# Attention with one stationary for both parts of g, row sums on GpSimd, the exponential in PSUM, maxima a fixed lead ahead; a down filter with 64 zero columns

## The chip, the core and the metric

One core of one Trainium2 chip runs the whole program. The metric is the device time of one execution in microseconds, from the first to the last instruction and what lies around it. The time before is 6588.67 us, the median of three runs (6586.02 to 6589.44).

## What is computed

Eight images of 128 channels x 64 x 64 pixels (4096 pixels) go through four layers. The change touches the first and the third.

```python
def _L0_conv_ref(x, w_theta, w_phi, w_g, w_last):
    xf = x.reshape(B, C, H * W)                       # B 8, C 128, H * W 4096
    theta = jnp.einsum('kc,bcn->bkn', w_theta, xf)    # 64 channels each
    phi = jnp.einsum('kc,bcn->bkn', w_phi, xf)
    g = jnp.einsum('kc,bcn->bkn', w_g, xf)
    attn = jax.nn.softmax(jnp.einsum('bkn,bkm->bnm', theta, phi), axis=-1)
    y = jnp.einsum('bnm,bkm->bkn', attn, g)
    out = jnp.einsum('ck,bkn->bcn', w_last, y).reshape(B, C, H, W)
    return out + x
```

The second layer is a dilated convolution with Fourier transforms. The third is a 3 x 3 convolution, upsampling by 2 with a 12-tap filter along each axis, a leaky ReLU, and the same filter with downsampling. Its last pass, down along the rows, is the other place the change touches. The fourth layer is a linear attention.

## The kernel before, in words

The images are done one after another in a hardware loop; each engine has its own instruction stream and the order is written out by hand, with a semaphore for each step. Within an image come `prep`, the attention blocks, and the layers `conv1` to `mlp`.

**Precision.** Float32 values are split into a rounded part (float32r, name ending in H) and the remainder (L), and products are summed over the parts. A float32r matmul is one instruction record in the trace; a plain float32 matmul (outputs, back, rows, the filter) is two records.

**Attention.** Queries are taken in 8 blocks of 512 columns (`j`), keys in 32 tiles of 128 (`i`, the step). For each block the row maximum over all keys is found first, by a pass of rough scores: `maxpass` (L312) writes psA, VectorE's `maximum` (L937) reduces it. After 32 of these, `maxima` (L942 to L947) makes the block's maximum and splits it; TensorE's `rows` (L319) turns it into two rows, and ScalarE's `row` (L712) writes these into ThL, so that the scores come out with the maximum subtracted. While block j is worked on, the maxima of block j + 1 are found: `max_steps` spreads 32 of them over steps 1 to 25.

One step, before, by engine:

- TensorE: the two score matmuls of step i + 3 (L324, L325) into one of two psS banks, once the exponential has freed the bank; one or two `maxpass`; then three product matmuls into psY: gH by PH (L368), gL by PH (L369), gH by PL (L370). gH carries a column of ones (and gL of zeros), so row 64 of psY is the softmax's denominator.
- ScalarE: exponential of psS into P in SBUF (L731), then a rounded copy P to PH (L740).
- VectorE: PL = P - PH (L976), then one or two `maximum`.
- GpSimd: nothing in the attention; in `prep` it casts PhS into PhA (L1264), and clears the edges of the next layer's padded images (L1247).

In the next block's steps the finished block is completed: at step 3 ScalarE saves psY to Y (L723), at 5 TensorE multiplies by w_last (`outputs`, L332, four matmuls of 129 columns into psZ and psQ), at 7 VectorE divides by the denominator (`scaled`, L960 and L964), at 9 TensorE transposes (`back`, L339), at 11 VectorE adds to the image (`add`, L970). `rows` is at step 27. The last block has no maxima of a successor; ScalarE and VectorE make the padded input of the next layer there, seven pieces (`padded1`, L718 and L954). The last block's own completion lies in `conv1` (L387), between its rows of matmuls.

**Filter.** `down_rows` (L602) has Z (69 x 128 columns) as the stationary and the 64 columns of dnm moving, two accumulating float32 matmuls for each of 64 image rows, in eight groups `p` of 16 matmuls (32 records). Groups 0 to 2 come first; the other five are interleaved in `keys_values` with `tokens` (L613) and `product` (L621) of the fourth layer.

## Time and profile before

| | us |
|---|---|
| three runs | 6588.67, 6586.02, 6589.44 |
| the profiled execution's own time | 6585.78 |
| its span, first to last instruction | 6583.9 |
| TensorE (PE) busy | 6281.3 (95%) |
| VectorE (DVE) busy | 4316.1 (66%) |
| ScalarE (ACT) busy | 3928.1 (60%) |
| GpSimd (POOL) busy | 673.6 (10%) |

The mean granted TensorE clock is 0.952 of full speed. A matmul's duration in the trace runs until its last result is written, so neighbours overlap and the sums of busy time say less than the distance between two starts; the same holds, less strongly, for VectorE and ScalarE. PEld is the load of the stationary operand. The eight images repeat the same pattern, attention first.

### The profile page before, as it was taken

The page shows a single profiled execution, that of the slowest core. Times are in us where ns is not written, and L with a number is a line of the kernel's source. Part 1 is how long each engine was busy: PE and PEld are TensorE (multiplying, and loading weights), DVE is VectorE, ACT ScalarE, POOL GpSimd, SP SyncE. Part 2 cuts the span into 40 slices and gives each one's busy share as a digit, 9 for nine tenths or more (in the row PEclk, how much of TensorE's full clock was granted, in tenths as well). Part 3 has the DMA queues.
Part 4 walks back from the last instruction along what each step waited for, and adds up shares of the span by engine and source line. Part 5 has one row for each costly group of instructions (what it writes and reads, how often), then busy time and mean ns, then how long its engine had stood idle before and what let it go on. Part 6 is the DMA issues. An engine that isn't in the chain of part 4 may idle for free.

```text
span 6583.9 us, 120957 instructions
## 1 busy us (share of the span) xinstructions
PE 6281.3 (95%) x38136; PEld 4808.4 (73%) x38136; DVE 4316.1 (66%) x8507; ACT 3928.1 (60%) x7171; POOL 673.6 (10%) x1348
## 2 busy tenths in 40 slices
PE   8999999999999999999999999999999999999999
PEld 5678956778567885678856788567885678866788
DVE  7863678636786467864578545785458854588545
ACT  5874368743687436864368643686436864368643
POOL 0010200102001020010200102001120011200111
PEclk9999899998999989999899998999989999899998
DMA  0000000000000000000000000000000000000000
GB/s 26 1 1 1 0 27 1 1 1 0 27 1 1 1 0 27 1 1 1 0 27 1 1 1 3 24 1 1 1 10 17 1 1 1 16 11 1 1 1 13
DMA packets 22691, 41.89 MB, mean 6 GB/s; under 512 B 3949, under 2 KB 5559, under 8 KB 22199
## 3 DMA queue, kind: packets, MB, share of 16 engines
q1 hardware_dynamic: 22199, 35.65, 1.7%
q8 instruction: 270, 4.42, 0.3%
q14 instruction: 222, 1.82, 0.1%
HBM read 18.86 MB, written 16.78 MB: 5 GB/s over the span
## 4 chain that ended last, share of the span: by engine, by line
PE 83%; DVE 8%; issue 4%; ACT 4%; DMA 1%; SPq 0%; DVEq 0%; ACTq 0%; POOL 0%; POOLq 0%
PE bank L312 7%; PE bank L324 7%; PE bank L325 7%; PE bank L368 7%; PE bank L494 7%; PE bank L370 7%; PE bank L369 7%; PE bank L602 5%; PE bank L387 4%; PE bank L574 4%; DVE mx L937 3%; PE bank L613 2%; PE bank L554 2%; PE bank L564 1%; PE bank L399 1%
## 5 line engine op out<-in xcount | busy, mean ns | idle before, releaser
L976 DVE TENSOR_TENSOR PL<-P,PH 128x512 fp32r<-128x512 f32 x2048 | 1395.9, 684 | 320.6 <-ACT PH L740 318.6
L937 DVE TENSOR_REDUCE mx<-bank 128x1 f32<-128x512 f32 x2048 | 1362.3, 686 | 141.8 <-PE bank L312 86.9
L731 ACT ACTIVATE P<-bank 128x512 f32<-128x512 f32 x2048 | 1219.1, 595 | 367.5 <-PE bank L325 264.5
L740 ACT ACTIVATE PH<-P 128x512 fp32r<-128x512 f32 x2048 | 1293.9, 632 | 61.2
L312 PE MATMUL bank<-PhS,ThH 128*128 128x512 f32 x2048 | 787.1, 417 | 41.6 <-DVE PhS L926 28.2
L324 PE MATMUL bank<-ThH,PhS 128*128 128x512 f32 x2048 | 820.2, 401 | 6.6 <-ACT ThL L712 6.2
L325 PE MATMUL bank<-ThL,PhA 66*128 66x512 f32 x2048 | 819.6, 400 | 0.0
L368 PE MATMUL bank<-PH,gH 128*65 128x512 f32 x2048 | 814.3, 398 | 3.9 <-DVE PL L976 3.9
L370 PE MATMUL bank<-PL,gH 128*65 128x512 f32 x2048 | 809.0, 395 | 0.0
L369 PE MATMUL bank<-PH,gL 128*65 128x512 f32 x2048 | 808.4, 395 | 0.0
L312 PEld LDWEIGHTS bank<-PhS,ThH 128*128 128x128 f32 x2048 | 386.4, 191 | 244.4 <-DVE mx L937 167.9
L324 PEld LDWEIGHTS bank<-ThH,PhS 128*128 128x128 f32 x2048 | 389.8, 190 | 226.3 <-ACT P L731 26.7
L325 PEld LDWEIGHTS bank<-ThL,PhA 66*128 66x128 f32 x2048 | 390.7, 191 | 86.5
L370 PEld LDWEIGHTS bank<-PL,gH 128*65 128x65 f32 x2048 | 278.2, 136 | 196.8 <-issue 2.6
L369 PEld LDWEIGHTS bank<-PH,gL 128*65 128x65 f32 x2048 | 279.9, 137 | 188.8 <-issue 3.0
L841 ACT ACTIVATE S1H<-bank 66x276 fp32r<-66x276 f32 x512 | 203.5, 398 | 277.4 <-PE bank L556 277.4
L368 PEld LDWEIGHTS bank<-PH,gH 128*65 128x65 f32 x2048 | 282.2, 138 | 104.3 <-DVE PL L976 14.8
L574 PE MATMUL bank<-dnw_sb,Yt 128*69 128x64 f32 x4096 | 344.7, 227 | 4.5 <-DVE Yt L1115 4.5
L1273 POOL MEMSET Fc<- 64x4096 f32 x8 | 28.1, 3515 | 3092.7 <-PE bank L387 3092.7
L602 PE MATMUL bank<-dnm_sb,Z 69*128 69x64 f32 x2048 | 326.2, 337 | 4.1 <-DVE Z L1120 4.1
L602 PEld LDWEIGHTS bank<-dnm_sb,Z 69*128 69x128 f32 x2048 | 321.9, 252 | 5.9 <-DVE Z L1120 5.2
L574 PEld LDWEIGHTS bank<-dnw_sb,Yt 128*69 128x69 f32 x4096 | 310.4, 142 | 15.8 <-DVE Yt L1115 5.7
(233 smaller groups left out, 10729.9 us busy)
## 6 DMA issues: line engine op xcount, KB each, us to landing
X_sb<-x SPq DMA_DIRECT2D x64, 256.0 KB, 3.8
out<-oo SPq DMA_DIRECT2D x64, 256.0 KB, 2.9
w<-w SPq DMA_DIRECT2D x1, 576.0 KB
w<-w SPq DMA_DIRECT2D x1, 288.0 KB
wkv<-wkv SPq DMA_DIRECT2D x1, 128.0 KB
ident_sb<-ident SPq DMA_DIRECT2D x1, 64.0 KB
wth_sb<-wth SPq DMA_DIRECT2D x1, 64.0 KB
wph_sb<-wph SPq DMA_DIRECT2D x1, 64.0 KB
```

What stands on the lines that cost most here:

```text
L312: pe.matmul(psA[s % 2][:, :], ThH[:, j * BW + t * 128:j * BW + (t + 1) * 128], PhS[:, k * BW:(k + 1) * BW], start=True, stop=True).then_in ...
L324: pe.matmul(psS[i % 2][:, :], PhS[:, i * 128:(i + 1) * 128], ThH[:, blk], start=True, stop=False)
L325: pe.matmul(psS[i % 2][:, :], PhA[:, i * 128:(i + 1) * 128], ThL[:, blk], start=False, stop=True).then_inc(s_ready, 1)
L368: pe.matmul(psY[par][0:CB + 1, :], gH[:, i, :], PH[:, i % 4, :], start=i == 0, stop=False)
L369: pe.matmul(psY[par][0:CB + 1, :], gL[:, i, :], PH[:, i % 4, :], start=False, stop=False)
L370: pe.matmul(psY[par][0:CB + 1, :], gH[:, i, :], PL[:, i % 4, :], start=False, stop=i == MC - 1).then_inc(pv_done, 1)
L574: last = pe.matmul(bank[6 + s][0:HK, (c * 2 + h) * W:(c * 2 + h + 1) * W], Yt[:, s, c * HU + h * HK:c * HU + (h + 1) * HK], dnw[:, :], sta ...
L602: last = pe.matmul(bank[p % 2][:, s * H:(s + 1) * H], Z[:, h, 8 * ORDER[p] + s, :], dnm[:, h, :], start=h == 0, stop=h == 1)
L731: act.activation(P[:, i % 4, :], psS[i % 2][:, :], ACT.Exp).then_inc(exp_done, 1)
L740: act.activation(PH[:, i % 4, :], P[:, i % 4, :], ACT.Copy).then_inc(ph_done, 1)
L937: v.reduce_max(mx8[:, t, k:k + 1], psA[s % 2][:, :], AX.X).then_inc(a_used, 1)
L976: v.tensor_tensor(PL[:, i % 4, :], P[:, i % 4, :], PH[:, i % 4, :].bitcast(f32), ALU.subtract).then_inc(pl_done, 1)
```

## The change

- **Products.** gH and gL stand side by side in one tensor gA, after a column of ones: one matmul of gA's columns 1 to 128 by PH gives gH x PH in rows 0 to 63 of psYH and gL x PH in rows 64 to 127. The product by PL (`low`) goes to a second bank psYL, with the ones column in front, one step later. A step has five matmuls.
- **Denominator.** The sum over the keys of PH is formed on GpSimd: 29 adds of 128 x 512 a block (`sums`), two running sums by even and odd steps and one add of both. Two tiles of 32 (DIRECT) are summed by TensorE with a stationary of one column of ones. `outputs` brings the sums together with a third matmul per 128 queries.
- **Exponential in PSUM.** ScalarE writes it back into its psS bank; the rounded copy and VectorE's subtraction read it there. P is gone. psS has three banks, and the scores of step i + 2 wait for the subtraction of step i - 1. PH has six buffers, PL four.
- **Maxima.** One `maxpass` a step, six steps ahead (LEAD), running over the block's end; the first ones of block 1 lie between `prep` and the first block. `rows` is at step 28, ScalarE's `row` at 29.
- **Completion.** ScalarE saves psYH (`save_high`) after the next block's first exponential, VectorE saves psYL (`save_low`) after its first subtraction. `outputs` and `scaled` come in two halves (steps 5 and 9, 7 and 11) with one bank, `back` at 13, `add` at 15; in `conv1` one row later each.
- **GpSimd in prep.** The clearing of the padded images' edges moves from after the eight casts to after the fourth.
- **Filter.** dnm gets 64 more columns of zeros, and all but the last matmul of a group moves 128 columns; the zeros fall on the next row's columns, which the next matmul overwrites.

Left out of the diff below: renamed semaphores, allocations, the prep copies, and VectorE's changed counts.

```diff
-ROW_STEP = 27
-MAX_LAG = 1
+ROW_STEP = 28
+LEAD = 6
-SAVE_STEP, Z_STEP, SCALE_STEP, BACK_STEP, ADD_STEP = 3, 5, 7, 9, 11
+Z_STEPS, SCALE_STEPS, BACK_STEP, ADD_STEP = (5, 9), (7, 11), 13, 15
+NS, NPH, NPL = 3, 6, 4
+DIRECT = (MC // 2 - 1, MC - 1)
+ADDS = MC - 3
+DW = 2 * H
...
-        psS, psA, psY, psZ, psQ = bank[0:2], bank[3:5], (bank[2], bank[5]), bank[6], bank[7]
+        psS, psA, psYH, psYL, psZ = bank[0:NS], bank[3:5], bank[5], bank[6], bank[7]
...
+        def ahead(m):
+            return m // MC + 1, m % MC
...
+            def outputs(g, par, half):
+                if half == 0:
+                    pe.wait_ge(yH_saved, g + 1)
+                    pe.wait_ge(yL_saved, g + 1)
+                    pe.wait_ge(sum_step, (g + 1) * ADDS)
+                    pe.wait_ge(x1_done, g + START)
+                else:
+                    pe.wait_ge(zs_done, 2 * g + 1 + START)
+                for t in range(2):
+                    n = slice((2 * half + t) * 128, (2 * half + t + 1) * 128)
+                    pe.matmul(psZ[:, t * ZW:(t + 1) * ZW], YH[:, n], wlastH[:, :], start=True, stop=False)
+                    pe.matmul(psZ[:, t * ZW:(t + 1) * ZW], YL[0:CB + 1, n], wlastL[:, :], start=False, stop=False)
+                    last = pe.matmul(psZ[:, t * ZW + C:(t + 1) * ZW], sumA[:, par, n], ones2[:, :], start=False, stop=True)
                 last.then_inc(z_ready, 1)
...
+            def low(b, T):
+                j, i = divmod(T, MC)
+                g = b * NB + j
+                if i == 0 and not is_first(j):
+                    pe.wait_ge(yL_saved, g)
+                pe.matmul(psYL[0:CB + 1, :], gA[:, i, 0:CB + 1], PL[:, T % NPL, :], start=i == 0, stop=i == MC - 1).then_inc(pvL_done, 1)
...
+                    T = j * MC + i
+                    if i == ROW_STEP and not is_last(j):
+                        pe.wait_ge(x1_done, g + START)
+                        rows(g + 1)
+                    if T >= 1:
+                        pe.wait_ge(pl_done, g * MC + i)
+                    if i + 2 < MC or not is_last(j):
+                        if i + 2 == MC:
                             pe.wait_ge(row_written, g + 2)
+                        scores(T + 2)
+                    if T >= 1:
+                        low(b, T - 1)
+                    if i in Z_STEPS and not is_first(j):
+                        outputs(g - 1, 1 - par, Z_STEPS.index(i))
                     if i == BACK_STEP and not is_first(j):
                         back(g - 1)
                     if not is_last(j):
+                        to, s = ahead(T + LEAD)
+                        if to < NB:
+                            maxpass(g + (to - j), to, s)
                     pe.wait_ge(ph_done, g * MC + (i + 1))
-                    pe.wait_ge(pl_done, g * MC + (i + 1) + START)
-                    pe.matmul(psY[par][0:CB + 1, :], gH[:, i, :], PH[:, i % 4, :], start=i == 0, stop=False)
-                    pe.matmul(psY[par][0:CB + 1, :], gL[:, i, :], PH[:, i % 4, :], start=False, stop=False)
-                    pe.matmul(psY[par][0:CB + 1, :], gH[:, i, :], PL[:, i % 4, :], start=False, stop=i == MC - 1).then_inc(pv_done, 1)
+                    if i == 0 and not is_first(j):
+                        pe.wait_ge(yH_saved, g)
+                    if i in DIRECT:
+                        pe.matmul(psYL[0:CB + 1, :], onecol[:, :], PH[:, T % NPH, :], start=False, stop=False)
+                    pe.matmul(psYH[:, :], gA[:, i, 1:2 * CB + 1], PH[:, T % NPH, :], start=i == 0, stop=i == MC - 1).then_inc(pvH_done, 1)
...
-                        last = pe.matmul(bank[p % 2][:, s * H:(s + 1) * H], Z[:, h, 8 * ORDER[p] + s, :], dnm[:, h, :], start=h == 0, stop=h == 1)
+                        n = min(DW, BW - s * H)
+                        last = pe.matmul(bank[p % 2][:, s * H:s * H + n], Z[:, h, 8 * ORDER[p] + s, :], dnm[:, h, 0:n], start=h == 0, stop=h == 1)
...
                     act.wait_ge(s_ready, g * MC + (i + 1))
-                    act.wait_ge(pl_done, g * MC + (i - 3) + START)
-                    act.activation(P[:, i % 4, :], psS[i % 2][:, :], ACT.Exp).then_inc(exp_done, 1)
-                    if i == SAVE_STEP and not is_first(j):
-                        save(g - 1, 1 - par)
-                    if i == ROW_STEP + 3 and not is_last(j):
+                    act.activation(psS[T % NS][:, :], psS[T % NS][:, :], ACT.Exp).then_inc(exp_done, 1)
+                    if i == 0 and not is_first(j):
+                        save_high(g - 1, j - 1)
+                    if i == ROW_STEP + 1 and not is_last(j):
                         row(g + 1, columns(j + 1))
...
                     act.wait_ge(exp_done, g * MC + (i + 1))
-                    act.wait_ge(pv_done, g * MC + (i - 3) + START)
-                    act.activation(PH[:, i % 4, :], P[:, i % 4, :], ACT.Copy).then_inc(ph_done, 1)
+                    if T >= NPH and T % 2 == 0:
+                        old, tile = divmod(T - NPH, MC)
+                        act.wait_ge(pvH_done, g * MC + (i - NPH + 2))
+                        act.wait_ge(sum_step, g * ADDS + ((old - j) * ADDS + max(added(tile), added(tile + 1))))
+                    act.activation(PH[:, T % NPH, :], psS[T % NS][:, :], ACT.Copy).then_inc(ph_done, 1)
...
-                    v.tensor_tensor(PL[:, i % 4, :], P[:, i % 4, :], PH[:, i % 4, :].bitcast(f32), ALU.subtract).then_inc(pl_done, 1)
+                    v.tensor_tensor(PL[:, T % NPL, :], psS[T % NS][:, :], PH[:, T % NPH, :].bitcast(f32), ALU.subtract).then_inc(pl_done, 1)
+                    if i == 0 and not is_first(j):
+                        save_low(b, j - 1)
+                    to, s = ahead(T + LEAD - 1)
+                    if to < NB:
+                        maximum(b, to, s)
+                        if s == MC - 1:
+                            maxima(b, j + 1)
+                    if i in SCALE_STEPS and not is_first(j):
+                        scaled(b, j - 1, SCALE_STEPS.index(i))
...
+            def sums(b, j, par):
+                g = b * NB + j
+                for i in range(2, MC):
+                    if i in DIRECT:
+                        continue
+                    T = j * MC + i
+                    to = sumB[:, :] if i % 2 else sumA[:, par, :]
+                    of = PH[:, (T - 2) % NPH, :].bitcast(f32) if i < 4 else to
+                    pool.wait_ge(ph_done, g * MC + (i + 1))
...
+                    pool.tensor_tensor(to, of, PH[:, T % NPH, :].bitcast(f32), ALU.add).then_inc(sum_step, 1)
+                pool.wait_ge(sum_step, g * ADDS + (ADDS - 1))
+                plain(pool)
+                pool.tensor_tensor(sumA[:, par, :], sumA[:, par, :], sumB[:, :], ALU.add).then_inc(sum_step, 1)
...
                     pool.tensor_copy(PhA[0:CB, ck], PhS[0:CB, ck]).then_inc(phA_done, 1)
+                    if k == 3:
+                        for q in range(2):
+                            pool.wait_ge(out_sem[q], b * (NB // 2) * 16 + START)
+                        plain(pool)
+                        zeros((PH1, PL1), DIL, zero1)
+                for j in range(NB):
+                    sums(b, j, j % 2)
...
-    z["dnm"] = dn.reshape(2, HK, H).transpose(1, 0, 2)
+    z["dnm"] = np.concatenate([dn.reshape(2, HK, H).transpose(1, 0, 2), np.zeros((HK, 2, DW - H), np.float32)], 2)
```

## Rows read from the trace of the kernel before

**Rows 1.** Busy time, second image's attention: length, PE, PEld, DVE, ACT, POOL, clock.

```profile
894.00:1269.60 375.60, 373.06 (x1645) 256.39 (x1646) 320.54 (x550) 316.69 (x534) 0.00 (x0) 0.99 0.00 1
```

**Rows 2.** Timeline of TensorE around an outputs: start us, us, engine, line, operation.

```profile
1095.22 0.40 PE L325 MATMUL bank<-ThL,PhA 66*128 66x512 f32 x1
1095.45 1.06 PE L332 MATMUL bank<-wlast_sb,Y 65*128 65x129 f32 x8
...
1096.58 0.40 PE L368 MATMUL bank<-PH,gH 128*65 128x512 f32 x1
```

**Rows 3.** Timeline of ScalarE: the row writes of five blocks, and the last save.

```profile
893.64 0.59 ACT L712 ACTIVATE ThL<-bank 2x512 fp32r<-2x512 f32 x1 [7.14 <-PE bank L319]
...
1082.78 0.59 ACT L712 ACTIVATE ThL<-bank 2x512 fp32r<-2x512 f32 x1 [0.78 <-PE bank L319]
...
1130.36 0.59 ACT L712 ACTIVATE ThL<-bank 2x512 fp32r<-2x512 f32 x1 [0.53 <-PE bank L319]
...
1225.53 0.59 ACT L712 ACTIVATE ThL<-bank 2x512 fp32r<-2x512 f32 x1 [0.52 <-PE bank L319]
...
1269.62 0.59 ACT L723 ACTIVATE Y<-bank 65x512 f32<-65x512 f32 x1 [1.73 <-PE bank L370]
```

**Rows 4.** Timeline of VectorE in a stretch where it never waits.

```profile
1155.42 0.68 DVE L976 TENSOR_TENSOR PL<-P,PH 128x512 fp32r<-128x512 f32 x1
...
1156.62 0.68 DVE L976 TENSOR_TENSOR PL<-P,PH 128x512 fp32r<-128x512 f32 x1
```

**Rows 5.** Timeline of ScalarE in the last block, where it never waits.

```profile
1240.07 0.63 ACT L740 ACTIVATE PH<-P 128x512 fp32r<-128x512 f32 x1
...
1241.22 0.63 ACT L740 ACTIVATE PH<-P 128x512 fp32r<-128x512 f32 x1
```

**Rows 6.** Timeline of TensorE: the third image's down filter and the stage's end.

```profile
2387.74 19.29 PE L602 MATMUL bank<-dnm_sb,Z 69*128 69x64 f32 x96 [0.51 <-DVE Z L1120]
...
2436.04 3.74 PE L602 MATMUL bank<-dnm_sb,Z 69*128 69x64 f32 x32
2443.44 3.73 PE L602 MATMUL bank<-dnm_sb,Z 69*128 69x64 f32 x32
2464.08 0.45 PE L637 MATMUL bank<-lnk_sb,kvt_sb 65*65 65x64 f32 x4 [0.45 <-DVE kvt_sb L1174]
```

**Rows 7.** Busy time (columns as in rows 1): the first L602, L407, the end of L613/L621.

```profile
1575.00:1580.00 5.00, 5.00 (x25) 5.00 (x25) 0.00 (x0) 0.00 (x0) 0.00 (x0) 0.50 0.00 0
1317.00:1327.00 10.00, 9.53 (x141) 8.81 (x139) 3.44 (x10) 4.11 (x11) 0.00 (x0) 1.00 0.01 2
1635.00:1640.00 5.00, 4.64 (x32) 3.79 (x29) 4.44 (x12) 1.43 (x4) 0.00 (x0) 1.00 0.00 0
```

**Rows 8.** Groups by line: shapes, count, busy us, mean ns, idle before and releaser.

```profile
L740 ACT ACTIVATE PH<-P 128x512 fp32r<-128x512 f32 x2048 | 1293.9, 632 | 61.2
L731 ACT ACTIVATE P<-bank 128x512 f32<-128x512 f32 x2048 | 1219.1, 595 | 367.5 <-PE bank L325 264.5
...
L921 DVE TENSOR_TENSOR ThL<-bank,ThH 64x512 fp32r<-64x512 f32 x64 | 43.2, 674 | 45.6 <-ACT ThH L704 45.6
...
L1264 POOL CAST PhA<-PhS 64x512 fp32r<-64x512 f32 x64 | 39.0, 609 | 252.2 <-ACT PhS L706 252.2
L704 ACT ACTIVATE ThH<-bank 128x512 fp32r<-128x512 f32 x64 | 38.3, 598 | 36.9 <-PE bank L283 36.8
```

**Rows 9.** Timeline of VectorE and TensorE: scaled, maxima, rows.

```profile
1098.77 0.23 DVE L960 RECIPROCAL rec<-bank 128x2 f32<-128x2 f32 x2
...
1099.71 0.68 DVE L976 TENSOR_TENSOR PL<-P,PH 128x512 fp32r<-128x512 f32 x1
...
1128.49 0.18 DVE L942 TENSOR_REDUCE mxn<-mx 128x4 f32<-128x32 f32 x1
...
1129.17 1.29 DVE L976 TENSOR_TENSOR PL<-P,PH 128x512 fp32r<-128x512 f32 x2
1129.29 1.03 PE L319 MATMUL bank<-ident_sb,mxHL 128*2 128x128 f32 x8
```

More of the change, by code:

```diff
@@ L686, in _ @@
                 rows(b * NB)
+                for s in range(2):
+                    maxpass(b * NB + 1, 1, s)
                 pe.wait_ge(thL_done, (b + 1) * NB)
@@ L689, in _ @@
                 pe.wait_ge(row_written, b * NB + 1)
-                scores(0, columns(0))
-                scores(1, columns(0))
-                pe.wait_ge(exp_done, b * NB * MC + 1)
-                scores(2, columns(0))
+                scores(0)
+                scores(1)
+                for s in range(2, LEAD):
+                    maxpass(b * NB + 1, 1, s)
                 blocks(pe, b, one)
@@ L753, in layer1 @@
                         feature(r - 1)
-                    if r == 2:
+                    if r == 3:
                         padded1(b, NB - 1)
@@ L968, in add, with scaled @@
-            def add(j, g):
-                v.wait_ge(zt_ready, g + 1)
+            def scaled(b, j, half):
+                v.wait_ge(z_ready, b * (2 * NB) + (2 * j + half + 1))
+                v.reciprocal(rec[:, 2 * half:2 * half + 2], psZ[:, C:C + ZW + 1:ZW]).then_inc(rec_ready, 1)
+                v.wait_ge(rec_ready, b * (2 * NB) + (2 * j + half + 1))
+                v.tensor_tensor(Zs[:, 2 * half:2 * half + 2, :], psZ[:, 0:2 * ZW].rearrange("p (t c) -> p t c", t=2)[:, :, 0:C],
+                                rep(rec[:, 2 * half:2 * half + 2], 2, C), ALU.mult).then_inc(zs_done, 1)
@@ L970, in add, with save_low @@
+            def add(b, j):
+                v.wait_ge(zt_ready, b * NB + (j + 1))
                 v.tensor_tensor(X[:, columns(j)], psZ[:, :], X[:, columns(j)], ALU.add).then_inc(x1_done, 1)
+            def save_low(b, j):
+                v.wait_ge(pvL_done, b * (NB * MC) + (j + 1) * MC)
+                v.tensor_copy(YL[0:CB + 1, :], psYL[0:CB + 1, :]).then_inc(yL_saved, 1)
             def one(b, j, par):
[L973 removed]
                 for i in range(MC):
[L975 to L983 removed]
+                    T = j * MC + i
+                    v.wait_ge(ph_done, b * (NB * MC) + (T + 1))
+                    if T >= NPL and T % 2 == 0:
+                        v.wait_ge(pvL_done, b * (NB * MC) + (T - NPL + 2))
+                    v.tensor_tensor(PL[:, T % NPL, :], psS[T % NS][:, :], PH[:, T % NPH, :].bitcast(f32), ALU.subtract).then_inc(pl_done, 1)
[8 more added lines that the diff above has]
+                        scaled(b, j - 1, SCALE_STEPS.index(i))
@@ L984, in one @@
                     if i == ADD_STEP and not is_first(j):
-                        add(j - 1, g - 1)
+                        add(b, j - 1)
                     if is_last(j) and i in PAD_STEPS:
                         padded1(b, PAD_STEPS.index(i))
+                if is_last(j):
+                    save_low(b, j)
             def layer1(b):
@@ L1230, in _ @@
                 prep(b)
-                maxima(b * NB)
+                maxima(b, 0)
+                for s in range(LEAD - 1):
+                    maximum(b, 1, s)
                 blocks(v, b, one)
```

181 lines of the change are left out of this document (79 added, 102 removed).

## Prediction

> **What bounds the kernel now.** I read the busy time of each engine over one image's attention first, because attention is what most of the diff touches: in 375.6 us TensorE is busy 373.1, VectorE 320.5, ScalarE 316.7, GpSimd 0, at a granted clock of 0.99 [rows 1]. TensorE is the bound, but the other two are close behind, so the second question is how fast each could go alone. For that the durations of the groups are too long, since neighbours overlap; I take the distance between starts from the timelines. A 512-column float32r matmul starts 0.23 us after the one before (L325 at 1095.22, its follower at 1095.45) [rows 2]. A step has six of them (maximum, two scores, three products with g): 1.38 us, and 32 steps are 44.2 of the 47.58 us from one block's row write to the next (1082.78 to 1130.36) [rows 3]. VectorE, where it never waits, needs 1.20 us for one subtraction and one maximum (1155.42 to 1156.62) [rows 4]. ScalarE needs 1.15 us for one exponential and one rounded copy (1240.07 to 1241.22) [rows 5]. So with one matmul less, 5 x 0.23 = 1.15 us, three engines stand within 0.05 us of each other and VectorE becomes the longest.
>
> The other part, the down filter L602, is read from its own timeline: 96 records in 19.29 us (0.20 each) at the start of the stage, and 32 in 3.74 (0.117 each) near its end, the same work [rows 6]. The stretch inside the first 96 shows the reason: TensorE busy all the time at a granted clock of 0.50, the 1.2 GHz level; L407's stretch, whose 66 columns stand under a 64-wide stationary, shows 1.00, and so does the end of the L613/L621 stretch although TensorE waits there [rows 7].
>
> **Attention, part by part.** *TensorE, per block.* gH and gL side by side make one 128-wide stationary, so two matmuls by PH become one: 32 x 0.23 = 7.4 us removed. Added: two DIRECT matmuls (0.46), and in outputs twelve matmuls where there were four. Four took eight records in (1.13 - 0.23) = 0.90 us, 0.1125 a record [rows 2]; sixteen more records are 1.8 us. Twelve of the 24 are issued at step 5 and twelve at step 9, 1.35 us each. TensorE's total: 32 x 1.15 + 0.5 + 2.7 + about 1.4 for rows and back, 41.4 us.
>
> *VectorE, per block.* 32 x 1.20 = 38.4. The subtraction now reads the exponential from PSUM; L921 subtracts from PSUM now, in 674 ns [rows 8] against 0.68 us for L976 from SBUF [rows 4], so I take no change. Added: save_low, one 512-column operation, 0.60. Kept: scaled (0.94 from 1098.77 to 1099.71, now in two dependent halves, so 1.2), add (0.60), maxima (1128.49 to 1129.17, 0.68) [rows 9]. Sum 41.5 us.
>
> The Trainium skill speaks against this source: "VectorE: DVE Perf Modes", section on the TRN2 errata, gives VectorE's PSUM-source operations 120 cycles of fixed cost and SBUF-source ones 58. That would be an estimated 65 ns on every subtraction, 2.1 us a block, and the sum below would lose some 115 us. By that rule rival 6 would decide; the trace so far disagrees (674 ns against 0.68 us [rows 4, 8]).
>
> *ScalarE, per block.* 32 x 1.15, save_high and row 0.6 each: 38. Its copy now reads PSUM (L704 598 ns against L740's 632 [rows 8]). No row shows ScalarE writing PSUM; the exponential could be 30 ns shorter, by the same difference, or, if reading and writing one bank took turns, up to its whole 595 ns longer. I take no change: L731 reads PSUM already, and the two copies show the far side of the engine mattering by 34 ns only.
>
> *GpSimd, per block.* 29 new adds of 128x512 in some 44 us, so 1.5 us each is the cover. Nearest row: a one-input cast of 512 columns at 609 ns [rows 8]. Two inputs: from 0.61 up to three times that, 1.83; I take twice, 1.2, which is hidden. Who waits for it: ScalarE's copy six tiles later, and outputs, five steps into the next block.
>
> *Waits.* TensorE's scores(T+2) now wait for the subtraction of tile T-1, so TensorE can't run ahead of VectorE; VectorE has about 1.0 us in hand (scores, 0.23 + 0.40, exponential 0.6, copy 0.6, against two steps and a half). Three things use more than that. (a) save_high stands in ScalarE's queue between exponential 0 and copy 0, and waits for the block's last PH matmul; counted from the end of subtraction 30, that ends at 1.4, copy 0 at 2.55, and subtraction 0 starts at 2.57 instead of 1.72: 0.85 us. (b) row stands the same way before copy 29: rows start at 1129.29 and row at 1130.36, 1.07 later [rows 3, 9]; copy 29 comes 0.5 late. (c) the two bursts of 1.35 us in outputs exceed the 1.0 in hand by 0.35 each: 0.7. Maxima's small operations, SBUF to SBUF, now run beside GpSimd's adds; no row shows that pair. Bounds: nothing, or three waits of one add (1.2) each. I take 0.5, one wait of about a cast (609 ns [rows 8]). Block: 41.5 + 2.05 + 0.5 = 44.1, gain 3.5.
>
> The Trainium skill, "SBUF — State Buffer", section on the two separate sides, has GpSimd and VectorE share one pair of SBUF ports, held for a whole instruction, and VectorE needs it for operations with two SBUF inputs or in a two-port mode. By that rule the step's subtraction is safe, since one of its inputs now lies in PSUM, and maxima pays the upper bound (rival 7). No run here shows it yet.
>
> *Sum per image.* Six inner blocks 6 x 3.5 = 21. The first block has no outputs, scaled, add or saves of a predecessor: 46.4 (four blocks from 893.64 to 1082.78, less three of 47.58) to about 41.5, gain 4.9; its five early maxima lie before the first subtraction, while block 6 does five fewer. The last block has no maxima and is ScalarE's before and after (pairs plus seven padded1 copies), 44.1 from 1225.53 to 1269.62 [rows 3]: no gain, 0.5 lost, since row comes a step earlier. conv1 is TensorE's and takes the sixteen extra output records: 1.8 lost. Together 23.6 us, times 8: **189 us**. At nothing: the pads' memsets, moved between GpSimd's casts, which wait for ScalarE's copies anyway (without that cover a few casts' time, 2 us an image); the larger weights and three memsets, once, in the start-up.
>
> **The filter.** A record with 129 columns under a 128-wide stationary takes 0.1125 us at full clock [rows 2], no more than 0.117 with 64 columns [rows 6]: the weight load is what these records wait for, and 128 columns fit beside it. So the zero columns are free if the clock is full, and they keep the array streaming. Then the stage costs 96 x 0.112 = 10.8, two token groups 2.1, four periods of 7.40 (2436.04 to 2443.44), and the unchanged end of 20.64 (2443.44 to 2464.08): 63.1 against 76.34. Gain 13.2 an image, **106 us** in eight. Bounds: nothing gained, and at half clock twice 0.1125 instead of 0.20 for some 130 slow records, 3 us an image lost; or some 15 gained, if the end quickens too.
>
> **Sum.** 6585.8 (the profiled execution; the median of the runs is 3 higher) - 189 - 106 = 6291, so 6294 for the median.
>
> **Rivals.**
> 1. *ScalarE's exponential in place is slow* (slower). It reads and writes one bank; with a whole second pass the pair is 1.15 + 0.6 = 1.75 us and ScalarE is the bound in all eight blocks: 256 x 1.75 + 24 (saves, rows, padded1, stalls) = 472 us instead of 375.6, +96, less the filter's 13, +83 an image: about 7250. It decides from a pair of 1.42, an exponential of 0.86. For it: no row has ScalarE write PSUM. Against it: reading there is the quicker side [rows 8]. Chance 0.05.
> 2. *The zeros don't raise the clock*: 6294 + 106 + 20, about 6420. For it: half of the moving operand is 0, and no row shows such a stretch. Against it: the columns are still streamed. Chance 0.13.
> 3. *Coupling eats more.* Three engines within 0.05 us a step, each waiting on the next; blocks of 46 instead of 44.1 are 1.9 x 7 x 8 = 106: about 6400. For it: none of the three has room to catch up. Chance 0.12.
> 4. *GpSimd binds.* An add above 1.5 us makes a block 29 adds long; at 1.83, 53 us, 5.5 above today's in seven blocks and some 9 in the last: about 6850. It turns slower than before at 1.67. For it: no two-input operation of GpSimd is in the trace. Chance 0.04.
> 5. *Fewer stalls than counted*, blocks at VectorE's 41.5: 2.6 x 6 x 8 = 125 less, about 6170. Chance 0.08.
> 6. *Subtracting from PSUM takes longer.* ScalarE's two sources differ by 34 ns [rows 8]; as much the other way on VectorE is 1.1 us a block, 61 us: about 6355. Against it: L921. The errata table above is this rule, with a larger figure. Chance 0.03.
> 7. *Maxima waits for GpSimd three times a block*: 3.6 us instead of 0.5, 3.1 x 7 x 8 = 174: about 6470. This is what the shared pair of ports would do. Against it: GpSimd is idle a fifth of the time, and VectorE has TensorE behind it only at the row write two steps later. Chance 0.05.
>
> **How the numbers follow.** The forecast has 0.50, and its own range, 6250 to 6340, is the stalls halved or doubled. The range takes in rivals 2, 3 and 6 and part of 5, and leaves out 1, 4 and 7: 6205 to 6430. Slower comes from rivals 1 and 4, 0.08 with what is unforeseen; a change within 0.2% (13 us, about what a measurement of this kernel can tell from none) is a narrow strip, 0.02; the rest, 0.90, is faster.
>
> **What would show it.** Right: a block of 44 us between row writes, VectorE starts 1.20 us apart, TensorE waiting briefly on VectorE, one PH matmul a step, GpSimd adds near 1.2 us; in the filter, clock near 1.0 and 32 records in under 4 us from the start. Wrong: exponentials well above 600 ns, ScalarE waiting on GpSimd, a clock of 0.5 in the filter, or blocks above 46 us with VectorE waiting most of all for ScalarE.

## The result and the profile after

The median fell from 6588.2 to 6497.9 us (four runs each), a ratio of 0.986 with a 95% interval of 0.9834 to 0.9885: 90 us gained where 294 were forecast, and outside the range. The profiled execution is the quickest of the four, 6477.1 us (span 6475.3). What each part gave, in profiled executions:

| per image, us | before | forecast | after |
|---|---|---|---|
| inner block, row write to row write (image 2, mean of six) | 47.6 | 44.1 | 47.2 |
| attention, first row write to last save (image 2) | 376.0 | 350.7 | 372.3 |
| filter, first L602/L635 to L637/L670 | 76.3 | 63.1 | 61.4 in six images, 71.0 in two |
| filter, sum over eight images | 617.1 | 511 | 510.6 |

So the filter's stages gave their 106 us in this execution, and attention, where 25.3 an image were expected, 3.7 in image 2 and 29 over all eight. The rows of image 2 on ScalarE's timeline (columns as in [rows 3]): the first, second and last row write, and the last save.

```profile
877.24 0.59 ACT L747 ACTIVATE ThL<-bank 2x512 fp32r<-2x512 f32 x1 [7.06 <-PE bank L331]
918.11 0.59 ACT L747 ACTIVATE ThL<-bank 2x512 fp32r<-2x512 f32 x1 [3.24 <-PE bank L331]
...
1201.32 0.59 ACT L747 ACTIVATE ThL<-bank 2x512 fp32r<-2x512 f32 x1 [4.17 <-PE bank L331]
...
1249.51 0.60 ACT L759 ACTIVATE YH<-bank 128x512 f32<-128x512 f32 x1 [0.85 <-PE bank L397]
```

The chain of work that ended last shifted from TensorE towards VectorE: first its line on the page of the kernel before, then the engines' busy time and the chain on the page after.

```profile
PE 83%; DVE 8%; issue 4%; ACT 4%; DMA 1%; SPq 0%; DVEq 0%; ACTq 0%; POOL 0%; POOLq 0%
...
PE 5973.0 (92%) x37240; PEld 4654.7 (72%) x37240; DVE 4454.1 (69%) x8574; ACT 3750.1 (58%) x7171; POOL 3029.7 (47%) x3196
...
PE 61%; DVE 22%; issue 11%; ACT 5%; DVEq 1%; DMA 1%; SPq 0%; ACTq 0%; POOL 0%; POOLq 0%
```

The groups of the new operations (columns as in [rows 8]) are no reason for it. Each is as long as it was taken to be: the subtraction from PSUM 681 ns, the exponential in place 588, the copy from PSUM 597; GpSimd's additions, 1.3 us long, start 1.24 us apart where they follow one another.

```profile
L1016 DVE TENSOR_TENSOR PL<-bank,PH 128x512 fp32r<-128x512 f32 x2048 | 1388.3, 681 | 200.8 <-ACT PH L778 192.2
L778 ACT ACTIVATE PH<-bank 128x512 fp32r<-128x512 f32 x2048 | 1223.1, 597 | 135.0 <-ACT bank L766 10.3 <-POOL sumA L1315 3.3
L766 ACT ACTIVATE bank<-bank 128x512 f32<-128x512 f32 x2048 | 1205.2, 588 | 209.9 <-PE bank L338 207.4
L1315 POOL TENSOR_TENSOR sumA<-sumA,PH 128x512 f32<-128x512 f32 x896 | 1172.5, 1309 | 143.5 <-ACT PH L778 140.4 <-POOL sumA L1315 1.6
```

The timeline of VectorE, GpSimd and TensorE where a block's maxima are put together (columns as in [rows 9]) shows what is new:

```profile
1055.12 0.18 DVE L980 TENSOR_REDUCE mxn<-mx 128x4 f32<-128x32 f32 x1
1055.34 2.44 DVE L982 CAST mxr<-mxn 128x4 fp32r<-128x4 f32 x1
1057.82 0.17 DVE L984 COPY mxHL<-mxr 128x4 f32<-128x4 f32 x1
...
1055.24 1.30 POOL L1315 TENSOR_TENSOR sumB<-sumB,PH 128x512 f32<-128x512 f32 x1
1056.48 1.28 POOL L1315 TENSOR_TENSOR sumA<-sumA,PH 128x512 f32<-128x512 f32 x1
1060.70 1.28 POOL L1315 TENSOR_TENSOR sumB<-sumB,PH 128x512 f32<-128x512 f32 x1 [2.94 <-ACT PH L778]
...
1058.20 1.03 PE L331 MATMUL bank<-ident_sb,mxHL 128*2 128x128 f32 x8 [2.23 <-DVE mxHL L985]
1060.37 0.63 PE L324 MATMUL bank<-PhS,ThH 128*128 128x512 f32 x1
```

A cast of four columns takes 2.44 us and ends at 1057.78, within 0.02 us of the end of GpSimd's second addition (1056.48 + 1.28), the last that GpSimd had to do. TensorE stands in rows for 2.23 us, and its next 512-column matmuls take 0.63 us in place of 0.40. Before, all four of these small operations took 0.68 us [rows 9]. The view of the cast's line (ns: least, median, most) shows that it was often so:

```profile
L982 DVE CAST mxr<-mxn x64: 169/2408/2442, 69.4 to 6026.4; 128x4 fp32r<-128x4 f32 x64
```

The eight casts for an image's first block, with no additions beside them, take 0.17 us. Of the other 56, 40 end with GpSimd's second addition. In 16 the cast gets in behind the first, and the copy after it waits for the second; one of these:

```profile
202.36 1.19 DVE L982 CAST mxr<-mxn 128x4 fp32r<-128x4 f32 x1
203.58 1.18 DVE L984 COPY mxHL<-mxr 128x4 f32<-128x4 f32 x1
```

So each of the 56 pairs lasts until GpSimd has nothing left to do. The list of TensorE's waits (us in total, times, longest) shows who stood behind them:

```profile
PE bank L331 <- DVE mxHL L985: 133.7, 64, 2.4
```

The windows around it (columns as in [rows 1]) give the rest of the price: TensorE idle, and after that a granted clock of 0.50, the 1.2 GHz level.

```profile
1054.00:1056.00 2.00, 1.97 (x9) 1.09 (x7) 1.93 (x4) 1.78 (x4) 2.00 (x3) 1.00 0.00 0
1056.00:1058.00 2.00, 0.00 (x0) 0.00 (x0) 1.97 (x3) 0.00 (x0) 1.76 (x2) 1.00 0.00 0
1058.00:1060.00 2.00, 1.80 (x11) 1.20 (x12) 1.88 (x5) 0.71 (x2) 0.00 (x0) 0.87 0.00 0
1060.00:1062.00 2.00, 2.00 (x6) 1.50 (x5) 2.00 (x5) 1.57 (x3) 1.30 (x2) 0.50 0.00 0
```

In the filter, image 3 runs its first 96 records in 10.93 us against 19.29 [rows 6], but image 5 in 19.39, at a clock of 0.50. These are the timeline rows of both, with the start of L670 that ends image 3's stage, and a window inside image 5's first 96 (columns as in [rows 1]):

```profile
2351.07 10.93 PE L635 MATMUL bank<-dnm_sb,Z 69*128 69x128 f32 x96 [0.51 <-DVE Z L1164]
...
2412.44 0.45 PE L670 MATMUL bank<-lnk_sb,kvt_sb 65*65 65x64 f32 x4 [0.45 <-DVE kvt_sb L1218]
...
3955.86 19.39 PE L635 MATMUL bank<-dnm_sb,Z 69*128 69x128 f32 x96 [0.51 <-DVE Z L1164]
```

```profile
3960.00:3970.00 10.00, 10.00 (x48) 10.00 (x48) 0.69 (x1) 0.60 (x1) 0.00 (x0) 0.50 0.00 0
```

An image of the second sort costs 71.02 - 61.36 = 9.7 us more, and the profiled executions of the changed kernel's variants below have from none to eight of them. Probably this is the spread of the four runs too (6477 to 6509); only one of them was profiled. In the kernel before all eight were of that sort.

### The profile page after: what moved, and what is told of

It reads as the page before. It is cut to its first block, busy times and chain, and to the rows that moved or that the text cites. A ratio compares the mean times of both kernels' runs of the same rounds, so it can differ in the third digit from the quotient of the medians.

```text
span 6475.3 us, 127327 instructions
## 1 busy us (share of the span) xinstructions
PE 5973.0 (92%) x37240; PEld 4654.7 (72%) x37240; DVE 4454.1 (69%) x8574; ACT 3750.1 (58%) x7171; POOL 3029.7 (47%) x3196
## 4 chain that ended last, share of the span: by engine, by line
PE 61%; DVE 22%; issue 11%; ACT 5%; DVEq 1%; DMA 1%; SPq 0%; ACTq 0%; POOL 0%; POOLq 0%
DVE PL L1016 8%; PE bank L526 7%; DVE mx L975 6%; PE bank L419 4%; PE bank L606 4%; PE bank L337 4%; PE bank L635 4%; PE bank L324 4%; PE bank L338 3%; PE bank L367 3%; PE bank L397 3%; DVE mxr L982 2%; PE bank L586 2%; PE bank L596 1%; PE bank L331 1%
## 5 line engine op out<-in xcount | busy, mean ns | idle before, releaser
L1016 DVE TENSOR_TENSOR PL<-bank,PH 128x512 fp32r<-128x512 f32 x2048 | 1388.3, 681 | 200.8 <-ACT PH L778 192.2
L766 ACT ACTIVATE bank<-bank 128x512 f32<-128x512 f32 x2048 | 1205.2, 588 | 209.9 <-PE bank L338 207.4
L778 ACT ACTIVATE PH<-bank 128x512 fp32r<-128x512 f32 x2048 | 1223.1, 597 | 135.0 <-ACT bank L766 10.3
L1315 POOL TENSOR_TENSOR sumA<-sumA,PH 128x512 f32<-128x512 f32 x896 | 1172.5, 1309 | 143.5 <-ACT PH L778 140.4
L1315 POOL TENSOR_TENSOR sumB<-sumB,PH 128x512 f32<-128x512 f32 x768 | 996.1, 1297 | 171.2 <-ACT PH L778 170.8
L337 PE MATMUL bank<-ThH,PhS 128*128 128x512 f32 x2048 | 863.9, 422 | 48.2 <-DVE PL L1016 46.9
L397 PE MATMUL bank<-PH,gA 128*128 128x512 f32 x2048 | 830.4, 405 | 19.3 <-ACT PH L778 19.3
L367 PE MATMUL bank<-PL,gA 128*65 128x512 f32 x2048 | 832.8, 407 | 1.5 <-DVE PL L1016 1.1
L397 PEld LDWEIGHTS bank<-PH,gA 128*128 128x128 f32 x2048 | 397.1, 194 | 125.7 <-ACT PH L778 49.8
L1375 POOL CAST XgH<-XhH 66x132 fp32r x512 | 207.4, 405 | 553.0 <-PE bank L588 436.3
L367 PEld LDWEIGHTS bank<-PL,gA 128*65 128x65 f32 x2048 | 288.5, 141 | 112.2 <-DVE YL L1008 16.5
```

The costliest lines, as they stand in the source:

```text
L337: pe.matmul(psS[T % NS][:, :], PhS[:, i * 128:(i + 1) * 128], ThH[:, blk], start=True, stop=False)
L367: pe.matmul(psYL[0:CB + 1, :], gA[:, i, 0:CB + 1], PL[:, T % NPL, :], start=i == 0, stop=i == MC - 1).then_inc(pvL_done, 1)
L397: pe.matmul(psYH[:, :], gA[:, i, 1:2 * CB + 1], PH[:, T % NPH, :], start=i == 0, stop=i == MC - 1).then_inc(pvH_done, 1)
L766: act.activation(psS[T % NS][:, :], psS[T % NS][:, :], ACT.Exp).then_inc(exp_done, 1)
L778: act.activation(PH[:, T % NPH, :], psS[T % NS][:, :], ACT.Copy).then_inc(ph_done, 1)
L1016: v.tensor_tensor(PL[:, T % NPL, :], psS[T % NS][:, :], PH[:, T % NPH, :].bitcast(f32), ALU.subtract).then_inc(pl_done, 1)
```

## The experiments

Theory 1: a VectorE operation that has all its operands in SBUF waits for GpSimd; TensorE stands behind it, and its clock falls. Theory 2: three engines of nearly equal pace hold one another up. Theory 3: the fall of the clock costs most of it. Theory 4: GpSimd's pace binds.

**1. The rounded maxima in PSUM.**

```diff
-v.tensor_copy(mxr[:, :], mxn[:, :]).then_inc(mx_step, 1)
+v.tensor_copy(psZ[:, 0:4].bitcast(f32r), mxn[:, :]).then_inc(mx_step, 1)
...
-v.tensor_copy(mxHL[:, :, 0], mxr[:, :].bitcast(f32))
+v.tensor_copy(mxHL[:, :, 0], psZ[:, 0:4])
...
```

> The changed kernel with one difference: the rounded maxima (4 columns) are written to psZ in PSUM, not to mxr in SBUF, and read from there by the copy and the subtraction after it, so that none of the three has all its operands in SBUF. Theory 1 (a VectorE operation between SBUF and SBUF waits for GpSimd's queued additions; TensorE then stands still and its clock falls): the cast takes 0.17 to 0.2 us instead of 2.41, TensorE's wait for the maxima falls from 133.7 us to under 30, no stretch at a clock of 0.50 is left in an inner block, and the inner blocks fall from 47.2 us to about 44.5; with 56 such blocks 125 to 170 us less, about 6350. Theory 2 (three nearly equal engines hold one another up, the cast only shows it): the wait moves to the save of the upper rows and to the outputs, the blocks stay above 46.5, the time above 6460. Theory 4 (GpSimd's 1.24 us an addition sets the pace): the same, above 6460.

Measured: 6321.6 us, ratio to the kernel before 0.9594 (0.9578 to 0.961). The cast's line, and then two row writes on ScalarE's timeline:

```profile
L982 DVE CAST bank<-mxn x64: 165/166/167, 67.3 to 5872.0; 128x4 fp32r<-128x4 f32 x64
```

```profile
1028.36 0.59 ACT L747 ACTIVATE ThL<-bank 2x512 fp32r<-2x512 f32 x1 [1.09 <-PE bank L331]
1072.21 0.59 ACT L747 ACTIVATE ThL<-bank 2x512 fp32r<-2x512 f32 x1 [1.08 <-PE bank L331]
```

The cast never waits again, TensorE's wait in rows falls from 133.7 to 13.9 us, the clock is 1.00 in the windows around it, and an inner block takes 43.85 us (1072.21 - 1028.36; 43.76 to 43.86 over image 2). Attention is 348.7 instead of 372.3 in image 2, 190 us less over all eight. Three small operands moved give 176 us between the medians; theories 2 and 4 fall. The profiled executions are only 158 us apart (6477.1 and 6319.0), because six of the eight images ran the filter's start at the low clock here, and two in the changed kernel's (stage sum 549.8 against 510.6, 39 us).

In that block VectorE stands idle three times, of which these are the longest:

```profile
1034.63 0.69 DVE L1016 TENSOR_TENSOR PL<-bank,PH 128x512 fp32r<-128x512 f32 x1 [1.30 <-ACT PH L778]
...
1049.34 0.69 DVE L975 TENSOR_REDUCE mx<-bank 128x1 f32<-128x512 f32 x1 [0.59 <-PE bank L324]
```

**2. Small sums.** GpSimd adds 8 columns instead of 512; the denominators' other columns are a constant, so this part of the sums is left out.

```diff
-to = sumB[:, :] if i % 2 else sumA[:, par, :]
+to = sumB[:, 0:8] if i % 2 else sumA[:, par, 0:8]
...
```

> The changed kernel with GpSimd adding 8 of 512 columns in each of its additions (the denominators' other columns are left at a constant set once per image), all else alike. It takes away both GpSimd's pace and its hold on VectorE. Theory 1: the cast at 0.17 us, the padded subtraction of the last block at 0.69 instead of 1.53, inner blocks about 44.5, the last block about 45 instead of 48, time 6310 to 6350. Theory 4 gives the same here, and nothing for the kernel whose cast goes to PSUM. Theory 2: above 6460.

Measured: 6295.2 us, ratio 0.9549 (0.9529 to 0.957). Cast 170 ns, L992 682, inner blocks 43.8. The inner blocks gain nothing over experiment 1: with the cast out of its way, GpSimd's pace costs them nothing. The last block is 1.6 us shorter than there (40.56 between the last two saves against 42.15).

**3. Filler products.** Five extra products ahead of the wait, leaving the slow cast.

```diff
+for q in range(5):
+    pe.matmul(psZ[:, :], PhS[:, 0:128], ThH[:, columns(j)], start=True, stop=True)
 rows(g + 1)
```

> The changed kernel with five extra products of 512 columns into psZ ahead of TensorE's wait for the maxima, their result overwritten and never read. They leave the 2.41 us cast and fill the wait with work. Theory 3 (the fall of the clock behind the wait costs most of it): the granted clock stays at 1.00 through the block's end, the wait itself stays, and a block is 1 to 1.5 us shorter, 55 to 85 us in all. Theory 1 in its full form (both count): the same, and the kernel with the cast in PSUM gains 70 us more than this one. If the wait alone counts and the clock nothing: no difference, or some us more.

Measured: 6414.0 us, ratio 0.9755 (0.971 to 0.980); the filter's sum is that of the changed kernel (510.8). A cast on VectorE's timeline, and the windows behind it:

```profile
1050.46 2.46 DVE L984 CAST mxr<-mxn 128x4 fp32r<-128x4 f32 x1
```

```profile
1052.00:1054.00 2.00, 1.02 (x9) 0.60 (x8) 1.84 (x5) 0.00 (x0) 0.89 (x1) 1.00 0.00 0
1054.00:1056.00 2.00, 2.00 (x11) 1.39 (x9) 2.00 (x4) 1.66 (x3) 0.26 (x1) 1.00 0.00 0
```

The cast is as long as before, but TensorE now idles 0.98 us instead of 2.23 and the clock stays at 1.00. Image 2's attention takes 364.0 us; its first row write and last save here, then those of experiment 1:

```profile
875.27 0.59 ACT L749 ACTIVATE ThL<-bank 2x512 fp32r<-2x512 f32 x1 [7.09 <-PE bank L331]
...
1239.23 0.60 ACT L761 ACTIVATE YH<-bank 128x512 f32<-128x512 f32 x1 [0.84 <-PE bank L399]
```

```profile
858.08 0.59 ACT L747 ACTIVATE ThL<-bank 2x512 fp32r<-2x512 f32 x1 [7.04 <-PE bank L331]
...
1206.75 0.60 ACT L759 ACTIVATE YH<-bank 128x512 f32<-128x512 f32 x1 [0.85 <-PE bank L397]
```

That splits the loss: 372.3 - 364.0 = 8.3 us an image by the clock, 364.0 - 348.7 = 15.3 by the wait; over the seven blocks that have one, 1.2 and 2.2 us each. Theory 3 has a third of it, not most.

**4. The filter alone**, the 64 zero columns put into the kernel before.

```diff
-last = pe.matmul(bank[p % 2][:, s * H:(s + 1) * H], Z[:, h, 8 * ORDER[p] + s, :], dnm[:, h, :], start=h == 0, stop=h == 1)
+n = min(DW, BW - s * H)
+last = pe.matmul(bank[p % 2][:, s * H:s * H + n], Z[:, h, 8 * ORDER[p] + s, :], dnm[:, h, 0:n], start=h == 0, stop=h == 1)
...
```

> The kernel before with the 64 zero columns of the filter as its only difference. All theories: the filter's stage 61.4 us instead of 76.3 in an image whose clock holds at 1.00, about 106 us less in all (6482), some 10 us more for each image whose stage begins at a clock of 0.50. Theory 0 (the changed kernel's gain of 90 is the filter's alone and the attention as a whole gives nothing): 6475 to 6510, within 0.3% of the changed kernel.

Measured: 6552.7 us, ratio 0.9918 (0.9888 to 0.9949): a gain of 32, not 106. Seven of eight images ran their first 96 records at the low clock, as in the first of the rows below; one did not. The stage's sum is 568.5 instead of 617.1. So the expectation that the changed kernel's 90 us are the filter's alone does not hold: only the lowest of five runs, 6509.2, comes near them. Nor does all that the stage gains arrive: its sum is 48.6 us less, but the span is only 33.0 shorter (6550.9 against 6583.9). Of the difference, 11.7 us lie behind the stage: from its end to the next image's first row write (for the first image, from the start) it takes 550.2 us over eight images instead of 538.5. No run here shows why. TensorE's timeline:

```profile
4017.70 19.52 PE L604 MATMUL bank<-dnm_sb,Z 69*128 69x128 f32 x96 [0.51 <-DVE Z L1122]
...
4832.69 10.93 PE L604 MATMUL bank<-dnm_sb,Z 69*128 69x128 f32 x96 [0.51 <-DVE Z L1122]
```

**5. The filter with its two idle stretches filled**, on the kernel before.

```diff
 down_columns(G0 + (NGR - 2), 0)
+for q in range(4):
+    pe.matmul(bank[0][:, 0:2 * HU], upH[:, 0:128], S1H[:, 0, :], start=True, stop=True)
 down_columns(G0 + (NGR - 1), 1)
+...
```

> The kernel before with the 64 zero columns (as in the run of the filter alone) and, in addition, two times four products of 276 columns into a bank that is free then, in TensorE's two idle stretches of 0.56 and 0.51 us ahead of the filter; nothing reads them. Theory: in the filter alone most images began the filter at a granted clock of 0.50, where the zero columns give 5 us an image, and in the changed kernel six of eight began it at 1.00, where they give 15. If the idle stretches decide on the clock, all eight images take about 61.4 us here, the stage's sum is 492 instead of 617, and the time 6460 to 6475. If they do not decide, images at 71 us remain and the time is 6500 to 6550 as without the filler.

Measured: 6474.7 us (6473.4 to 6475.2), ratio 0.9824 (0.9807 to 0.984). All eight images run their first 96 records in 10.9 us; seven stages take 61.4 to 61.8 us and one 64.0, 496.4 in all. Image 6: the window ahead of its first 96 records, without idle time now, and the records:

```profile
4773.00:4775.00 2.00, 2.00 (x23) 1.78 (x23) 0.95 (x4) 0.40 (x1) 0.00 (x0) 1.00 0.00 0
```

```profile
4775.37 10.93 PE L610 MATMUL bank<-dnm_sb,Z 69*128 69x128 f32 x96
```

The same zero columns are worth 32 us or, with the idle stretches ahead of the stage filled, 115 (6589.5 - 6474.7). The spread between runs is gone too. The idle stretches alone do not decide: with both in place (0.56 and 0.51 us) six of eight images of the changed kernel kept the full clock, and one of eight in experiment 4. What tips an image to one side or the other is open.

**6. GpSimd's additions in halves**, on the changed kernel.

```diff
-pool.tensor_tensor(to, of, PH[:, T % NPH, :].bitcast(f32), ALU.add).then_inc(sum_step, 1)
+for h in range(2):
+    c = slice(h * 256, (h + 1) * 256)
+    last = pool.tensor_tensor(to[:, c], of[:, c], PH[:, T % NPH, c].bitcast(f32), ALU.add)
+last.then_inc(sum_step, 1)
```

> The changed kernel with each of GpSimd's additions of 512 columns issued as two of 256, all else alike. If VectorE's cast can come in between two GpSimd instructions, it waits for one half addition at most: about 0.3 to 0.8 us in place of 2.41, and the blocks fall to about 45.5. If it waits until GpSimd has nothing left to do, it stays at 2.2 to 2.8 us and the blocks at 47.5 or more.

Measured (one run): 6718.6 us, inner blocks of 49.4 to 50.7 in image 1. A pair of halves takes longer than a whole (1.36 to 1.40 us from start to start instead of 1.24), so GpSimd falls behind, and the cast waits for more of them, not fewer. The cast's line; then, on the timelines, one cast and GpSimd's last pair ahead of its idle time:

```profile
L982 DVE CAST mxr<-mxn x64: 169/4180/5837, 67.4 to 6262.9; 128x4 fp32r<-128x4 f32 x64
```

```profile
1095.12 4.17 DVE L982 CAST mxr<-mxn 128x4 fp32r<-128x4 f32 x1
...
1097.84 1.42 POOL L1317 TENSOR_TENSOR sumA<-sumA,PH 128x256 f32<-128x256 f32 x2
1103.03 1.42 POOL L1317 TENSOR_TENSOR sumB<-sumB,PH 128x256 f32<-128x256 f32 x2 [3.77 <-ACT PH L778]
```

It ends at 1099.29, with the last pair that GpSimd had to do (1099.26); three pairs, six instructions, ran while it waited. So it is in all 56 casts beside additions: none ends before GpSimd has nothing left to do. Cutting up the other engine's work did not let the cast in.

**7. Place or kind of operation?** The rounding done by a reduction over one element, still in SBUF.

```diff
-v.tensor_copy(mxr[:, :], mxn[:, :]).then_inc(mx_step, 1)
+v.reduce_max(mxr[:, :], mxn[:, :].rearrange("p (t o) -> p t o", o=1), AX.X).then_inc(mx_step, 1)
```

> The changed kernel with the rounding of the maxima, in SBUF as before, done by a reduction over one element in place of a copy; the strided copy and the subtraction after it stay. It asks whether the place of the operands makes the wait, or the kind of operation: the reduction just ahead (SBUF to SBUF, 186 ns) never waited. If the place does: 2.4 us for the rounding, blocks of 47.7 as before. If the kind does: 0.19 us for the rounding, and then the copy after it, the next of its kind, either takes 2.3 us in its place (blocks of 47.7) or, if its strided output keeps it out, 0.17 us (blocks of 43.8, time about 6320).

Measured (one run): 6462.8 us, inner blocks of 45.7 to 47.5. The lines of the rounding, of the copy and of the subtraction behind it:

```profile
L982 DVE TENSOR_REDUCE mxr<-mxn x64: 157/157/158, 67.9 to 6021.3; 128x4 fp32r<-128x4 f32 x64
...
L984 DVE COPY mxHL<-mxr x64: 170/1012/2448, 68.1 to 6021.5; 128x4 f32<-128x4 f32 x64
...
L985 DVE TENSOR_TENSOR mxHL<-mxn,mxr x64: 149/1297/1300, 68.2 to 6022.4; 128x4 f32<-128x4 f32 x64
```

The reduction, SBUF to SBUF like the cast, never waits; the next two operations wait in its place, in 37 of 56 cases the copy for one addition and the subtraction for the next, in 19 the copy for both. So theory 1 as it was stated is too wide: the kind decides together with the place. A strided output does not keep the copy out of it.

**8. The same with a two-input maximum.**

```diff
-v.tensor_copy(mxr[:, :], mxn[:, :]).then_inc(mx_step, 1)
+v.tensor_tensor(mxr[:, :], mxn[:, :], mxn[:, :], ALU.max).then_inc(mx_step, 1)
```

> The changed kernel with the rounding of the maxima done by a maximum of two SBUF inputs (the same one twice) in place of a copy. The two-input subtraction of the last block lasted 0.85 us longer beside GpSimd's additions, the cast 2.24. If two inputs in SBUF wait as a copy does: 2.4 us and blocks of 47.7. If they wait for one addition of GpSimd at most: 0.2 to 1.3 us, and what is left of the wait falls to the copy behind it, so that blocks are 46 to 47.7.

Measured (one run): 6475.1 us; the maximum takes 1754 ns (median) and 2468 at most, inner blocks 46.1 to 47.7. Two SBUF inputs wait as a copy does: in 32 of 56 cases for both additions, in 24 for one, and then the copy behind waits for the other (up to 1195 ns).

**9. The last block's sums on TensorE**, with the rounding in PSUM.

```diff
+if is_last(j) and i == 1:
+    pe.matmul(psYL[0:CB + 1, :], onecol[:, :], PH[:, (T - 1) % NPH, :], start=False, stop=False)
-if i in DIRECT:
+if i in DIRECT or (is_last(j) and i >= 1):
...
+pool.memset(sumA[:, (NB - 1) % 2, :], 0.0).then_inc(sum_step, ADDS)
```

> The changed kernel with the rounded maxima in PSUM and, in each image's last block, the denominators of all 32 tiles summed by TensorE (one more product a tile into psYL, as two tiles a block have it already), GpSimd setting its sum to zero instead of adding. Theory 1 (in the last block the padded subtraction, between SBUF operands, and GpSimd's additions hold each other up): the subtraction takes 0.69 us instead of 1.54, the last block 40.6 us as with the small sums, instead of 42.15: 13 us less than with the cast in PSUM alone, about 6305, ten us to either side for each image whose filter begins at the other clock. Rival: the extra products cost TensorE what GpSimd gives back, no change from 6317.

Measured: 6278.9 us, ratio 0.9547 (0.9511 to 0.9584). The median is 43 us below experiment 1, but 39 of it are the filter's (stage sum 510.9 against 549.8). Attention is 348.0 against 348.7: the last two saves are 41.62 us apart, not 40.6, though the subtraction did become short. In the windows of that block TensorE is busy without a gap, so here the rival was nearer. The subtraction's line and one window:

```profile
L994 DVE TENSOR_TENSOR PL<-X_sb,PH x64: 679/681/693, 385.7 to 5910.5; 128x512 fp32r<-128x512 f32 x64
```

```profile
1165.00:1170.00 5.00, 5.00 (x26) 3.81 (x26) 3.75 (x8) 4.41 (x10) 0.00 (x0) 1.00 0.00 0
```

**10. All three together** (experiments 1, 9 and the filler of 5).

> The changed kernel with all three: rounded maxima in PSUM, the last block's denominators on TensorE, and the eight products in the idle stretches ahead of the filter. If the three are independent: attention as in the run before it, filter at 61.4 us in all images (58 us less than the 549.8 of the run with the cast in PSUM): 6240 to 6255. If the fillers do not hold the clock: about 6305.

Measured: 6259.5 us (6257.8 to 6267.4), ratio 0.9501 (0.9486 to 0.9517), 238 us below the changed kernel. All eight filter stages take 61.4 to 61.8 us, 492.2 in all, 57.6 less than in experiment 1. The chain on the page is TensorE's to 80%, where it was 61:

```profile
PE 80%; DVE 9%; issue 5%; ACT 4%; DMA 1%; SPq 0%; DVEq 0%; ACTq 0%
```

## Why the prediction was wrong

**The step that failed** is the last term of the waits: "Maxima's small operations, SBUF to SBUF, now run beside GpSimd's adds ... I take 0.5, one wait of about a cast". It measured 2.2 us of wait and 1.2 of a lower clock, 3.4 a block (experiments 1 and 3), close under the upper bound of 3.6. With 3.4 in place of 0.5, 2.9 x 7 x 8 = 162 us of the 189 are gone. Its value was taken between far ends by a duration (a cast's) that has nothing to do with how long GpSimd has work; the prediction's own estimate of an addition, 1.2 us, times how many can be queued, was the better scale. What the lower clock takes after a wait is not in the sum at all.

Rival 7 was this mechanism, at 6470 and a chance of 0.05. Its price came out nearly right, by two additions and the clock instead of three additions. Both arguments against it failed. "GpSimd is idle a fifth of the time" is an average over the block: when the maxima are put together, GpSimd has one addition under way and one more to do (1055.24 and 1056.48). "VectorE has TensorE behind it only at the row write two steps later" overlooked that rows, which wait for maxima, stand in TensorE's queue ahead of the next scores, so the wait passes to all three engines at once.

The Trainium skill's "SBUF — State Buffer", in the section on the two separate sides, says that the two engines' shared ports are held for a whole instruction. The runs agree on which operations are kept out (copies and two SBUF inputs, not those with an operand in PSUM: 2408 ns against 166), but not, in most cases, on one instruction as the length: in 40 of 56 cases the cast waited for two additions, in 16 for one, and in experiment 6's row for six halves.

**Stalls (a) to (c) and VectorE's 41.5 us** were right in their sum: with the rounding in PSUM, inner blocks take 43.82, against 44.1 less the 0.5, 43.6. One by one the stalls were not: in experiment 1's block (a) is 1.30 us instead of 0.85, (b) is not there, and (c) is 0.24 and 0.59, 2.13 in all against 2.05. **The first block** was forecast at 41.5 and takes 40.9, or 38.9 once its own cast does not wait. **The last block** was taken as ScalarE's, 44.6 from row write to last save; it takes 48.2 in image 2, and 46.9 in experiment 1, which takes away the wait and the clock's fall ahead of it. The padded subtraction L992 has two SBUF inputs and takes 1.53 us (median) beside GpSimd's additions, as its line shows, and 0.68 without them (experiments 2 and 9); the prediction costed ScalarE's side of padded1 there and not VectorE's. Experiment 2, at 45.3, gives 1.6 us of the difference to GpSimd; the last 0.7 is open.

```profile
L992 DVE TENSOR_TENSOR PL<-X_sb,PH x64: 692/1532/1814, 410.4 to 6102.0; 128x512 fp32r<-128x512 f32 x64
```

**conv1's** 1.8 us were about right: between an image's last save and its filter it is 1.6 us longer (mean of eight). As much again, 1.7, is lost where the prediction put nothing: from the filter's end to the next image's first row write (552.0 us over eight images instead of 538.5). Experiment 4 loses 11.7 of these 13.5 with the filter's change alone.

**ScalarE and the PSUM subtraction** (rivals 1 and 6) went as taken: 588, 597 and 681 ns. The estimated 65 ns more that the errata table of the Trainium skill's "VectorE: DVE Perf Modes" would put on the subtraction do not appear: 681 against 0.68 us from SBUF [rows 4]. **GpSimd's** 1.24 us stands against 1.2, and rival 4 fell in experiment 2. **Rival 3**, coupling, fell in experiment 1.

**The filter** was right in its two regimes and wrong in taking one for all images. The forecast of 13.2 us an image fits none: 15.0 where the clock is full, 5.3 where it is not (76.34 - 71.02), and 20.7 in the first image, whose stage took 82.5 before. That five of the first, two of the second and this one come to the 106 is luck. Of the 1.8 by which a stage at full clock beats the forecast, the end that was held unchanged at 20.64 us gives 1.5 (19.13 us, from 2393.31 to 2412.44), as the prediction's upper bound had it. At the low clock the first 96 records take as long as before (19.39 against 19.29), and the 5.3 us are gained behind them; the 3 us that the lower bound would lose there did not come. "They keep the array streaming" was no promise of a full clock: the same records with the same zeros ran at either level, and only with the idle 0.56 and 0.51 us ahead of them filled did all eight images run them at the full one (experiments 4 and 5). Rival 2 was therefore half true: zeros did not bring the clock up within the first 96 records. Whether they hold a full clock better than 64 columns would is not shown, since no image of the kernel before had it there. The median of the changed kernel lies 21 us above its profiled execution, which would be two more images at the low clock.

Of the miss of 204 us, then, some 162 are the wait and the clock behind it beyond the 0.5 a block that the forecast had for them (experiment 1 gives 190 back, 28 of which were in the sum), and some 20, by that estimate, the filter's clock in the median. About 14 lie behind the filter, and the rest, some ten, in attention, where by experiment 1 an image's last block takes 2.3 us more than forecast, its six inner blocks together 1.3 more, and its first 2.6 less.

## What to carry to other kernels

When work is moved to GpSimd, list what VectorE does meanwhile between SBUF operands alone, however small, and price each at what GpSimd can have queued, not at its own duration; if such an operation stands on the path, give it a PSUM operand or a form that does not wait. Price a wait of TensorE with what the clock takes afterwards, and look just ahead of a stage, not only inside it, for idle time that can cost it the full clock. And compare stages, not medians, when one stage has two possible durations.

## What was not expected of the hardware

- A VectorE cast of 128x4 between SBUF operands lasted up to 2.44 us beside additions of 1.3 us, and up to 5.84 beside half additions of 0.74; writing to PSUM it lasted 0.17 in all 64 cases. A reduction between SBUF operands lasted 0.157 us in all 64. How many GpSimd instructions such an operation waits for is open: of 56 casts in the changed kernel 40 waited until GpSimd had nothing left and 16 until the end of one addition, of 56 beside half additions all until GpSimd had nothing left.
- TensorE's idle time at a block's end (2.23 us in the rows shown) cost 1.2 us more, on average, through the clock, which stood at 0.50 soon after it, and five products whose result nobody reads gave that back.
- GpSimd's addition of 256 columns takes 0.74 us, of 512 columns 1.29 and of 8 columns 0.20.
